# Two gated attention and expert layers: the gather as a stage of its own, fills in rows of 512 bytes, a shorter tail of the last batch

## What was changed

The gather gets its own step, ahead of the step in which VectorE adds its rows. Batches of the second layer get their front steps one by one, and the first of them does its 16 maxima in 8 steps. The tail of each layer's last batch takes steps 14 to 24 after the batch's first score tile, where it took 13 to 35. The second layer begins at step 95 (it was 102), part 1 at 70 (74), part 3 at 77 of its layer (76). The keys and values of the second layer are prepared 9 to 20 steps earlier. Each fill reads one row of 512 bytes per partition and writes it to every block, where it read 14,848 bytes three times; the second fill is issued at step 14 (it was 1, beside the first). The last results are added and stored two or three steps later after their loads.

```diff
-FILL = (DUMMY + TILES[0]) * D // 3
-FILL_AT = 1
+FILL_AT = [1, 14]
...
 AT = {
-    "results": -30, "stats": -26, "normalise": -25, "bias": 9, "turn": -22, ...
+    "gather": 0, "results": 0, "stats": -26, "normalise": -25, "bias": 9, "maxima": -12, "turn": -22, ...
...
-MAX_FIRST = -12
-MAX_UNITS = [1, 2, 2, 2, 1, 2, 2, 2, 1, 1]
-FRONT = {"results", "stats", "normalise", "turn", "project", "high", "low"}
+TAIL = {
+    "den": 14, "widen": 14, "rden": 15, "output": 16, "stats2": 17, "normalise2": 18, "turn2": 19, "router": 20, "route_exp": 21,
+    "ranks": 22, "plan": 23, "scatter0": 23, "scatter1": 23, "scatter2": 24, "scatter3": 24,
+}
+LAST = NS * (NB - 1)
+SECOND = 95
+RETURNED_FRONT = [
+    {"gather": 70, "results": 77, "stats": 77, "normalise": 78, "turn": 79, "project": 80, "high": 81, "low": 81, "maxima": 85,
+     "split": 93, "augment": 93},
+    {"gather": 73, "results": 82, "stats": 82, "normalise": 83, "turn": 85, "project": 87, "high": 88, "low": 88},
+    {"gather": 90, "results": 99, "stats": 99, "normalise": 100, "turn": 101, "project": 102, "high": 103, "low": 103},
+    {"gather": 93, "results": 104},
+]
+UNITS = [1, 2, 2, 2, 1, 2, 2, 2, 1, 1]
+UNITS_ALONE = [2] * 8
+FRONT = {"stats", "normalise", "turn", "project", "high", "low"}
 SECOND_FRONT = 6
-LAST = NS * (NB - 1)
-SECOND = 102
-TILE_AT = [51, 74, SECOND + 51, SECOND + 76]
+TILE_AT = [51, 70, SECOND + 51, SECOND + 77]
...
-KEYS_SPREAD_AT = [-18, LAST + 34]
-VALUES_AT = [[-2, -1, 0], [LAST + 35, LAST + 37, LAST + 39]]
-BLOCKS_AT = [-17, LAST + 37]
+KEYS_SPREAD_AT = [-18, LAST + 14]
+VALUES_AT = [[-2, -1, 0], [LAST + 26, LAST + 28, LAST + 30]]
+BLOCKS_BY_ACT_AT = [-17, LAST + 25]
+BLOCKS_BY_DVE_AT = [-17, LAST + 27]
...
 def at_step(n, stage):
     l, b = divmod(n, NB)
-    return SECOND * l + (SECOND_FRONT if b == 1 and stage in FRONT else NS * b) + AT[stage]
+    if l and stage in RETURNED_FRONT[b]:
+        return RETURNED_FRONT[b][stage]
+    if l == 0 and b == 1 and stage in FRONT:
+        return SECOND_FRONT + AT[stage]
+    return SECOND * l + NS * b + (TAIL[stage] if b == NB - 1 and stage in TAIL else AT[stage])
...
-        zeros = fw[:, :, :].rearrange("p s c -> p (s c)")[:, 0:FILL]
+        zeros = xt[:, 0, 0:D]
...
-                for n in due("results", k):
+                for n in due("gather", k):
                     if n >= NB:
                         gather(n - NB)
...
-                act.dma_start(routed[p].rearrange("k c -> (k c)").rearrange("(p h f) -> p h f", p=P, f=FILL), bcast(zeros, 1, 3)).then_inc(filled[p], 16)
+                act.dma_start(routed[p].rearrange("(k p) c -> p k c", p=P), bcast(zeros, 1, DUMMY + TILES[p])).then_inc(filled[p], 16)
...
-                    if k == return_at(b) + 2:
+                    if k == return_at(b) + 4:
                         add_results(1, b)
```

More of the change, by code:

```diff
@@ L89 @@
 AT = {
-    "results": -30, "stats": -26, "normalise": -25, "bias": 9, "turn": -22, "project": -20, "high": -19, "low": -19,
+    "gather": 0, "results": 0, "stats": -26, "normalise": -25, "bias": 9, "maxima": -12, "turn": -22, "project": -20, "high": -19, "low": -19,
     "split": -3, "augment": -2, "weigh0": 5, "weigh1": 9, "weigh2": 13, "sums": 13, "den": 15, "widen": 15, "rden": 17,
@@ L104 @@
 END = TILE_AT[3] + TILES[3] + LAG_OUT
-STEPS = range(AT["results"], END + 2 * NB + 1)
+STEPS = range(AT["stats"], END + 2 * NB + 1)
 KEYS_AT = [-21, LAST + 12]
-KEYS_SPREAD_AT = [-18, LAST + 34]
-VALUES_AT = [[-2, -1, 0], [LAST + 35, LAST + 37, LAST + 39]]
-BLOCKS_AT = [-17, LAST + 37]
+KEYS_SPREAD_AT = [-18, LAST + 14]
+VALUES_AT = [[-2, -1, 0], [LAST + 26, LAST + 28, LAST + 30]]
+BLOCKS_BY_ACT_AT = [-17, LAST + 25]
+BLOCKS_BY_DVE_AT = [-17, LAST + 27]
 SET_UP_AT = -14
@@ L133, in max_units @@
     for n in range(LAYERS * NB):
-        i = k - SECOND * (n // NB) - NS * (n % NB) - MAX_FIRST
-        if 0 <= i < len(MAX_UNITS):
-            found += [(n, sum(MAX_UNITS[:i]) + u) for u in range(MAX_UNITS[i])]
+        units = UNITS_ALONE if n == NB else UNITS
+        i = k - at_step(n, "maxima")
+        if 0 <= i < len(units):
+            found += [(n, sum(units[:i]) + u) for u in range(units[i])]
     return found
@@ L448, in load_rows @@
                 j = FIRST[p] + t
+                if t % SLOTS == 0:
+                    rows_from[p].update(offsets(p, 1, t, min(SLOTS, TILES[p] - t), (DUMMY + (0 if p // 2 else TILES[p] - 1)) * P * ROW[p // 2]))
                 if t == 0:
@@ L453, in load_rows @@
                         sp.wait_ge(padded[p], 16 * (E + 1))
-                if t % SLOTS == 0:
-                    rows_from[p].update(offsets(p, 1, t, min(SLOTS, TILES[p] - t), (DUMMY + (0 if p // 2 else TILES[p] - 1)) * P * ROW[p // 2]))
                 if j >= ROWS:
@@ L491, in _ @@
                         load_results(b)
-                    if k == return_at(b) + 2:
+                    if k == return_at(b) + 5:
                         store(b)
@@ L726, in _ @@
                     exps(n, s)
-                if k == FILL_AT:
-                    for p in range(PARTS // 2):
+                for p in range(PARTS // 2):
+                    if k == FILL_AT[p]:
                         fill_rows(p)
@@ L752, in _ @@
                         take_keys()
-                    if k == BLOCKS_AT[l]:
+                    if k == BLOCKS_BY_ACT_AT[l]:
                         mask_keys(l)
@@ L1335, in _ @@
                             values(l, j)
-                    if k == BLOCKS_AT[l]:
+                    if k == BLOCKS_BY_DVE_AT[l]:
                         mask_keys(l)
```

## What the kernel has to compute

```python
x = x + tanh(g_xattn[0]) * attention(layernorm(x), ctx, Wq, Wkv, Wo, bo)      # rope on q and k
x = x + tanh(g_ffn[0]) * top1_experts(layernorm(x), Wr, br, W1, b1, W2, b2)   # relu, 128 -> 256 -> 128
x = x + tanh(g_xattn[1]) * masked_attention(layernorm(x), ctx, ...)           # biases, key mask
x = x + tanh(g_ffn[1]) * top2_experts(layernorm(x), w_gate, w_gate_proj, w_up_proj, w_down_proj)
...
def top1_experts(x, ...):
    probs = softmax(x @ Wr + br); e = argmax(probs)
    return probs[e] * (relu(x @ W1[e] + b1[e]) @ W2[e] + b2[e])
def top2_experts(x, ...):
    p, e = softmax(top2(x @ w_gate.T))
    return sum(p[i] * ((silu(x @ gate[e[i]].T) * (x @ up[e[i]].T)) @ down[e[i]].T) for i in (0, 1))
```

## The kernel as it stood

| what | value |
|---|---|
| time, median of 3 runs | 484.18 us (483.91 to 485.64) |
| the profiled execution | 483.37 us, span in the profile 481.5 us |
| TensorE (PE) busy | 340.2 us, 71% |
| VectorE (DVE) busy | 254.6 us, 53% |
| ScalarE (ACT) busy | 155.6 us, 32% |
| GpSimd (POOL) busy | 153.2 us, 32% |
| mean granted TensorE clock | 0.83 |
| the two fills (routed<-fw), from issue to landing | 24.6 us, 5568 KB each |

### Its profile

One profiled execution on the slowest core, in us unless ns is written; L12 is line 12 of the kernel. 1 busy time (PEld: TensorE's weight loads), 2 busy tenths in 40 slices (PEclk: granted clock), 3 DMA queues, 4 the chain that ended last, 5 costly groups with the idle time before them and its releaser, 6 DMA issues. The chain is left out here.

```text
span 481.5 us, 6854 instructions
## 1 busy us (share of the span) xinstructions
PE 340.2 (71%) x2066; PEld 249.0 (52%) x2066; DVE 254.6 (53%) x846; ACT 155.6 (32%) x370; POOL 153.2 (32%) x172
## 2 busy tenths in 40 slices
PE   0658949998969862479208999997596486688670
PEld 0327524565437752468106565643286376578660
DVE  4659544776464574445116757865362462245542
ACT  1321333444413430233003444453142232244440
POOL 5211210314040342410035102174437456445450
PEclk9867787998865995779656999999588787799995
DMA  7236994300045938274410312004476365679934
GB/s 271 90 76 184 429 396 153 74 24 16 7 153 144 276 115 245 61 186 124 107 44 23 89 27 62 13 33 123 146 231 196 105 195 157 206 207 290 306 135 131
DMA packets 46404, 70.42 MB, mean 146 GB/s; under 512 B 7933, under 2 KB 28419, under 8 KB 45600
## 3 DMA queue, kind: packets, MB, share of 16 engines
q1 hardware_dynamic: 41904, 52.24, 37.3%
q10 hardware_dynamic: 944, 11.41, 5.8%
q0 software_dynamic: 3520, 6.34, 4.0%
HBM read 40.66 MB, written 21.81 MB: 130 GB/s over the span
## 5 line engine op out<-in xcount | busy, mean ns | idle before, releaser
L947 PE MATMUL ps_s<-xT,fw 128*128 128x128 f32 x488 | 79.1, 307 | 17.9 <-DVE xT L1285 13.6
L947 PEld LDWEIGHTS ps_s<-xT,fw 128*128 128x128 f32 x488 | 70.7, 219 | 21.5 <-DVE xT L1285 16.2
L652 ACT ACTIVATE probs<-ps_s 103x512 f32<-103x512 f32 (+1 forms) x96 | 56.2, 596 | 64.4 <-PE ps_s L856 61.0
L558 POOL DMA_INDIRECT routed<-pay,slot x48 | 47.8, 995 | 71.3 <-DVE slot L1245 52.1
L1136 DVE TENSOR_REDUCE negm<-ps_a 128x4 f32<-128x308 f32 x128 | 54.6, 471 | 28.6 <-PE ps_a L836 26.9
L576 POOL DMA_INDIRECT expert_out<-xt x46 | 45.3, 985 | 43.6 <-ACT xt L717 35.0
L1275 DVE SCALAR_TENSOR_TENSOR qr<-qr,ps_s 128x256 f32<-128x256 f32 x46 | 19.3, 419 | 59.3 <-ACT qr L707 37.1
L836 PE MATMUL ps_a<-ks,qs 128*128 128x308 f32 x128 | 41.5, 361 | 12.5 <-DMA qs<-qhl 6.5
L855 PE MATMUL ps_s<-qs,ks 128*103 128x512 f32 (+1 forms) x96 | 46.6, 485 | 1.9 <-ACT augT L645 1.3
L532 POOL TENSOR_SCALAR ve<-mv 128x4 f32<-128x4 f32 x16 | 3.7, 229 | 114.0 <-DVE mv L1086 114.0
L856 PE MATMUL ps_s<-augT,aug 128*103 128x512 f32 (+1 forms) x96 | 39.4, 411 | 0.0
(11 more groups left out here) (156 smaller groups left out, 557.0 us busy)
## 6 DMA issues: line engine op xcount, KB each, us to landing
fw<-f_in SPq DMA_DIRECT2D x46, 384.0 KB
routed<-fw ACTq DMA_DIRECT2D x2, 5568.0 KB, 24.6
fw<-f_in SPq DMA_DIRECT2D x30, 321.0 KB
qs<-qhl SPq DMA_DIRECT2D x128, 64.0 KB, 2.0
xt<-routed SPq DMA_DIRECT2D x46, 65.0 KB
xt<-routed SPq DMA_DIRECT2D x30, 64.0 KB
routed<-xt SPq DMA_DIRECT2D x30, 64.0 KB
routed<-pad SPq DMA_DIRECT2D x18, 65.0 KB, 1.8
```

Of the source, the lines that this page charges most:

```text
L558: pool.indirect_dma_start(out=routed[part_of(n)], out_offset=bass.IndirectOffsetOnAxis(ap=slot[c][:, t:t + 1], axis=0), in_=pay[c][:, (b % ...
L652: nc.scalar.activation(probs[0:KSIZE[j], s, :], ps_s[(NS * n + s) % SCORE_BANKS][0:KSIZE[j], :], ACT.Exp, scale=SCALE).then_inc(exp_ok, 1)
L947: last = nc.tensor.matmul(up_bank[j % 2][:, c * P:(c + 1) * P], weights_of(j)[:, c * P:(c + 1) * P], xT[j % 2][:, :], start=True, stop=True)
```

## Expected

TensorE, busy 71% of the span, was not taken as the bound where the change acts: it waits there on other engines. 18 + 9 + 2 + 5 - 4 = 30 us off 484 gives 454 us, range 440 to 468.

## Timing with the edit

Change in run time: -6.4%.

The changed kernel takes 453.84 us (median of ten runs, 448.84 to 455.9) against 484.05 us for the kernel before (480.72 to 486.43): a ratio of 0.936, 95% interval 0.932 to 0.940. The profiled execution of after has a span of 451.1 us.

The account below looks back on a forecast made before the run.

Parts of the forecast that it names:

- The forecast's 18 us for the 20.84 us stall: Between the layers: the third returned batch's gather and its wait run beside maxima and score tiles, saving 18 of 20.84 us.
- The step on part 1: Part 1: the 5.34 us stall goes, and most of the 6.46 us wait for first rows, by earlier scatter: 9 us.
- The forecast's loss of 4 us for the short tail: Part 0: the tail's VectorE, ScalarE and GpSimd chain falls among fewer expert tiles, so TensorE waits: 4 us lost.
- The other half: Part 1: the first two returned batches are gathered ahead of their use, so the 5.34 us stall goes; within the 9 us.
- The fills: 5 us forecast: Waits for q copies: fills in smaller, separated pieces end most of the 6.5 us, a gain of 5 us.
- The second layer's experts: 2 us forecast: Second layer: the earlier tail may take 2 of the 3.98 us wait for rows.
- The way to slower: 22,272 fill packets at 69 ns delay q copies and first scatters: 45 us lost, 499 us; chance of slower 0.04.

## Looking back

### Why the prediction was right in its total and wrong in its steps

The forecast was 454 us (440 to 468), the measured time 453.84 us. The total is right by luck: misses of several microseconds in both directions cancel. The steps are these.

**The main cause: a stall between the layers with two causes, both undone.** In the kernel before, TensorE stood still for 20.84 us before the second layer's first score tile. VectorE had come to the add for the second layer's third batch (its rows, gathered back from the first layer's experts) with twelve of the sixteen maxima reduced (the forecast read nine), ahead of those that TensorE's banks waited for, and that batch's gather was late because the last three stores of expert rows stood on SyncE's queue behind the 16 small copies that spread q over partitions (the q copies), which took 10.06 us. With the add moved behind the maxima and nothing else changed, the kernel took 477.12 us against 484.7, and 8.44 us of the stall stayed. With the copies also put behind the stores, the kernel took 470.93 us against 479.7, that wait was gone, and the stretch from part 1's last tile to the second batch's first score tile took 40.3 us, as in the changed kernel (40.2; 52.3 before). With the add put back ahead of the last maxima in the changed kernel, 8.28 us of stall returned and the time was 459.3 us. So the two moves together give 12.1 us, the largest part of the 30 us gained.

**The forecast's 18 us for the 20.84 us stall were too many by 6.** The mechanism and both moves were named, and up to the second layer's first score tile the gain is there: from part 1's last tile it takes 228.44 - 213.23 = 15.2 us, 18.6 less than before (256.03 - 222.19 = 33.8). What was missed is the price behind it: the first batch's twelve score tiles, which share TensorE with the second batch's maxima, take 253.42 - 228.44 = 25.0 us, where before they took 274.50 - 256.03 = 18.5 us. In the windows of the kernel after (us, busy PE, PEld, DVE, ACT, POOL, granted clock, DMA share, GB/s) TensorE first waits and then runs at a granted clock of 0.50, the lower of its two levels:

```profile
230.00:235.00 5.00, 3.22 (x18) 2.30 (x16) 1.82 (x4) 1.12 (x2) 3.58 (x4) 1.00 0.47 134
235.00:240.00 5.00, 3.25 (x12) 2.09 (x16) 3.24 (x12) 1.68 (x3) 0.00 (x0) 0.64 0.05 13
240.00:245.00 5.00, 5.00 (x22) 2.15 (x15) 3.39 (x11) 0.60 (x1) 2.53 (x3) 0.50 0.00 0
```

Over these twelve tiles TensorE is busy 21.17 us at a mean granted clock of 0.80, where before it was 18.19 us at 0.89; the rest of the 6.5 us is waiting. The likely source of the waits is the second batch's q copies, which now come behind the stores, from 222.59 on, so that the last of them land among these tiles. That isn't shown: the trace names no releaser for the waits of the maxima (1.8 us), and the third batch's add and front also stand among these tiles now. In the changed kernel with the add put back, where the stall came first and the copies had landed by then, these tiles took 19.6 us.

**The step on part 1 failed in its reason.** The forecast took most of TensorE's 6.46 us wait for part 1's first rows to go because the last batch scatters eleven steps earlier. The wait is 7.62 us after. GpSimd's last scatter and SyncE's queue in the kernel after show why:

```profile
165.32 0.96 POOL L574 DMA_INDIRECT routed<-pay,slot  x1 [0.31 <-issue]
...
179.98 0.38 SPq L483 DMA_DIRECT2D routed<-xt  x1
180.53 0.35 SPq L461 DMA_DIRECT2D fw<-f_in  x1
182.85 3.37 SPq L474 DMA_DIRECT2D xt<-routed  x7
```

The last scatter is issued 17 us before the row loads. The loads wait for their place behind the last store of part 0, so they follow part 0's last tile; before, it was the same order, the last scatter at 174.16 and the loads at 181.88. And the short tail makes part 0 later: its chain of steps falls among tiles 0 to 9, and the stretch to part 1's first tile grew from 51.4 to 57.5 us. With the first layer's long tail put back it took 51.8 us. The forecast's loss of 4 us for the short tail was of the right kind (6.1 us in the traces), but the gain that it was set against did not exist. The other half held: with the gathers of the second layer's first two batches ahead of their adds, part 1's fifteen tiles take 28.31 us in place of 36.22, where a stall of 5.34 us was counted; that part was read from the two traces and not tried alone. Together the forecast had 5 us here (9 less 4), the traces 1.8 us.

**The fills: 5 us forecast, 7.2 us in the traces, and not by the forecast's way.** The forecast took most of TensorE's 6.5 us wait for q copies to go. In the first layer's score tiles these waits went from 6.5 to 4.5 us, so 2 us came of it (over all kernels run, 6.5 to 8.9 us with the old fills, 3.9 to 5.9 with the new). TensorE's busy time and granted clock in these tiles (columns as above), with the sum of its waits for q copies, in the kernel before, after, and in the kernel before with the add alone moved, which has the old fills:

```profile
43.10:134.60 91.50, 78.03 (x439) 43.49 (x438) 56.37 (x182) 36.05 (x66) 16.85 (x19) 0.87 0.44 161
...
PE ps_a L836 <- DMA qs<-qhl: 6.5, 1, 6.5
...
40.20:127.40 87.20, 75.85 (x440) 42.95 (x439) 56.54 (x182) 36.24 (x66) 16.91 (x19) 0.92 0.60 169
...
PE ps_a L852 <- DMA qs<-qhl: 4.5, 3, 2.2
...
43.40:130.90 87.50, 73.29 (x440) 41.08 (x439) 56.29 (x182) 35.93 (x66) 16.90 (x19) 0.94 0.46 168
...
PE ps_a L839 <- DMA qs<-qhl: 7.4, 2, 6.2
```

The tiles are 4.4 us shorter after, but 2.2 us of that is TensorE's busy time at a higher granted clock, and the kernel with the old fills got as short a stretch (87.5 us) at 0.94. So that part can't be put down to the fills. The other 2.8 us come before the first score tile and were not in the sum; 2.0 + 2.8 = 4.8 us are what the traces give the fills. GpSimd and VectorE at the start, in the kernel before:

```profile
7.06 3.18 POOL L600 MEMSET fw<- 128x3712 f32 x1
...
7.13 3.77 DVE L1091 TENSOR_SCALAR nrm<-x,mv,rstd 128x128 f32<-128x128 f32 x4 [1.50 <-POOL rstd L533]
```

And after:

```profile
6.96 0.20 POOL L616 MEMSET xt<- 128x128 f32 x1
...
7.03 1.11 DVE L1107 TENSOR_SCALAR nrm<-x,mv,rstd 128x128 f32<-128x128 f32 x4 [1.49 <-POOL rstd L549]
```

VectorE's four normalising operations took 3.77 us beside GpSimd's write of 3712 columns of zeros and 1.11 us beside one of 128. With the fills changed alone the kernel took 475.86 us against 484.7, with the same 1.11 us. The Trainium skill, SBUF — State Buffer, § Who interferes with whom, says that GpSimd and a VectorE operation such as tensor_scalar in its two-port mode exclude each other for a whole instruction, by who starts first; the trace agrees, as GpSimd started 0.07 us earlier and VectorE ended 0.66 us after it.

**The second layer's experts: 2 us forecast, 9.4 us in the traces.** The forecast looked for 2 us of the short tail's in the wait for part 2's first rows. They are not there: part 2 starts 1.7 us sooner after the last score tile with either tail (14.6 us, 16.25 before). The tail gives about as much, but inside part 2: with the second layer's long tail put back, part 2 took 73.5 us in place of 70.9, and that kernel took 452.36 us against 479.7, about the changed kernel's ratio (0.937 and 0.936), so most of the 9.4 us isn't the tail's. For the earlier start, the part of the change that bears on it is that SyncE now reads the row addresses before it waits, which the forecast didn't price. In part 3, before, VectorE waited 2.98 us for the loads of the returned rows two steps after their issue, and TensorE 3.64 us behind it; with the add four steps after the load neither wait is seen. The same holds for every other kernel: with the old steps VectorE waited 2.8 to 3.6 us there, with the new ones not for a load. Neither change was tried alone, and up to 2 us of part 2 are unexplained (73.5 us with the long tail put back, 74.0 to 75.4 in the kernels with the old steps). VectorE and TensorE in part 3 of the kernel before:

```profile
447.10 0.69 DVE L1300 TENSOR_TENSOR x<-x,yin 128x512 f32<-128x512 f32 x1 [2.98 <-DMA yin<-expert_out]
...
449.53 0.71 PE L939 MATMUL ps_n<-fw,hid 128*128 128x128 f32 x4 [3.64 <-DVE hid L1277]
```

Part 3 and what follows also differ from run to run: 54.0 to 57.9 us in the kernels with the changed steps, 57.6 to 61.4 in those with the old ones.

**The way to slower did not come.** The forecast's strongest way to slower priced the fills' 22,272 packets at 69 ns each, 95 us of all queues. They took 0.088 x 451.1 x 16 / 22,448 = 28 ns each, and a fill landed after 23.7 us.

### What to carry to other kernels

When a long wait ends on a gather, follow back why the gather was late as well as why its user stood in the way: here 8 us of a 21 us stall were left with either of the two causes still in place. A transfer that others wait for belongs ahead of a row of small copies on the same queue, and the copies' own users may then pay: look for that price and put it into the sum. Making a producer earlier gains nothing while its consumer stands behind something else in an in-order list.

### What was not expected of the hardware

- Small packets cost the fills less than forecast. Both fills of 14.5 KB packets ran together at 428 GB/s from 50 to 55 us, and one fill of 512-byte packets ran alone at 297 GB/s from 47 to 52 us: slower, but 28 ns for a packet where 69 were priced. Of the q copies issued meanwhile, half landed within 6.6 us and all within 7.2 beside the second fill (72 to 90 us), where beside the two fills of before it was 9.5 and 10.7 us (43 to 72 us). The Trainium skill, DMA: Bandwidth & Descriptors, § Queues, rings and completion order, says that each DMA engine takes turns between its queues by the packet; these landings fit that, but the size of the packets and the number of fills at a time changed together, and no run here separates them.
- A set of 16 q copies holds SyncE's queue for 10.0 to 10.5 us, 0.63 to 0.65 us for each, in every run; a tile's store holds it for 0.37 us in the median.
